# The low part of channel-mix group 5, ahead of the cast of y

## The chip, the cores and the metric

The kernel runs on one core of a Trainium2 chip. The metric is the device time of one execution in microseconds (us), as the median of several runs.

## The reference

Two networks read the same normalised tokens and their results are added to the input.

```python
xn = layernorm(x)                                   # x: 8 sequences x 512 tokens x 256 channels, float32
x1 = ln(xn, ln1);  xm = mix(x1)                     # mix: token, its neighbours, per channel weights
k  = exp(min(xm @ Wk.T, 60));  v = xm @ Wv.T;  r = xm @ Wr.T
y_t = (a + eu*k_t*v_t) / (b + eu*k_t);  a = ed*a + k_t*v_t;  b = ed*b + k_t      # a scan over the tokens
x2 = x1 + (sigmoid(r) * y) @ Wo.T                   # time mix
x3 = ln(x2, ln2);  xm = mix(x3)
out1 = x3 + sigmoid(xm @ Fr.T) * (square(relu(xm @ Fk.T)) @ Fv.T)                # channel mix, hidden width 1024
logits = rmsnorm(xn) @ router.T                     # 16 experts; each takes its 256 best of 4096 tokens
out2 = mean over the experts of a token, weighted by softmax gates, of fc2(gelu(fc1(token)))
return x + out1 + out2
```

## The kernel before

Channels lie on the 128 partitions in two halves, so one sequence of 512 tokens is a tile of 128 x 2 x 512. The eight sequences (batches) are worked off one after the other. The first part normalises all tokens and works out the router's logits; then come passes b = 1 to 7 (`passes`), and then the 16 experts.

Pass b does the scan and the output projection of the time mix of batch b, the channel mix of batch b - 1 behind it, and the projections of batch b + 1. Beside this, VectorE searches the value at which each expert's list is cut: in the passes 1 to 6 (`search and not tail`) it counts logits above a candidate (`count`), TensorE adds the counts up over the partitions (`step_total`), and VectorE decides (`decide`), five times a pass. Pass 7 (`tail`) finishes the lists in another way.

Products are made from two parts of each number: a high part in a rounded format and a low part, which is the number less its high part. For the hidden layer of the channel mix there are 8 groups f of 128 rows. TensorE multiplies for group f (L275 to L277), ScalarE makes relu (L655), the high part (L657) and the square itself (L658), and VectorE subtracts: `hidden_low(b - 1, f)`, L1268. TensorE then multiplies both parts by the second weights (`hidden_out`, L890, L891 and, for the low part, L894). ScalarE begins group f only when the low part of group f - 2 is done, since it uses that buffer again.

For y, VectorE makes the high part by a cast (L1336), and GpSimd the low part by a subtraction (`y_low`, through the helper at L461). TensorE's `attention_out` multiplies first transposes (L960), then the high part (L966, L967), then, behind a wait for GpSimd, the low part (L972). VectorE's `norm2` begins with statistics of the result (L1386), small operations (L1149 and on), with `ffn_end` (L1369) among them; ScalarE then writes z2 (L664), and TensorE transposes it (L988). In between TensorE does hidden groups 6 and 7, the keys of the next batch (L860 and on) and the transposes of x4 (L980). ScalarE (L674, L675, L677) and VectorE (`mix`, L1259, L1261, L1262) go on from the transposes of z2.

`mix` is called twice a pass: mix 1 prepares batch b + 1 behind the scan, mix 2 the channel mix. Behind each, ScalarE casts (L610, one instruction for each half of the channels) and GpSimd subtracts each half (L461). In the first part of the kernel GpSimd does four more such subtractions, for the weights.

Every engine works off its own instructions in the order of the program text; semaphores order the engines among each other. VectorE's order in a pass is written out by hand: `wkv` with low parts 0 to 5 and decisions 0 to 3, mix 1, low parts 6 and 7, `norm2`, clamp of the keys, a count, the output of the batch before, mix 2, decision 4, the scan of the keys (L1275). The order on GpSimd in a pass is: low half of y, two halves for mix 1, a power for `norm2`, two halves for mix 2.

Of the kernel before, what the change touches and what calls it, by code (L numbers as in the profile page):

```python
# [55 lines left out]
def build(nc, x, params, w_proj, w_fk, w_fv, router_w, router_b, fc1, fc1_b, fc2, fc2_b, const, bits_i, bits_f, out):  # L56
# [4 lines left out]
    with ctx:  # L61
# [248 lines left out]
        def after(eng, signal, value):  # L310

            if not (isinstance(value, int) and value <= 0):
                eng.wait_ge(signal, value)
# [31 lines left out]
        def last_of(i, n):  # L345
            return isinstance(i, int) and i == n - 1
# [790 lines left out]
        def _(dve):  # L1137
# [42 lines left out]
            def second_variance(g):  # L1180
                s = of_batch(g)
                dve.wait_ge(rstd_ready, g + 1)
                ch.link(V.tensor_tensor(stat[:, 8, s], stat[:, 7, s], stat[:, 4, s], ALU.mult))
                ch.link(V.tensor_tensor(stat[:, 8, s], stat[:, 8, s], stat[:, 4, s], ALU.mult))
                V.tensor_scalar(stat[:, 5, s], stat[:, 8, s], EPS, None, ALU.add).then_inc(var2_ready, 1)

            def scales(g):
                s = of_batch(g)
                dve.wait_ge(rstd2_ready, g + 1)
                ch.link(V.tensor_tensor(stat[:, 8, s], stat[:, 4, s], stat[:, 6, s], ALU.mult))  # L1190
                tell(dve, V.scalar_tensor_tensor(stat[:, 9, s], stat[:, 0, s], -1.0, stat[:, 8, s], ALU.mult, ALU.mult), scales_ready, g + 1)
# [47 lines left out]
            def count():  # L1239
                V.tensor_scalar(junk[:, :], xs[:, :], cand[:, 0:1].bitcast(F32), None, ALU.is_ge, ALU.add,  # L1240
                                accum_out=cnt[:, 0:1]).then_inc(cnt_ready, 1)

            def decide(b, i):

                s = (b - 1) * STEPS + i
                dve.wait_ge(total_done, s + 2)
                o = K_[:, 1, 0:1] if i == STEPS - 1 else V_[:, 0, 0:1]
                ins = V.tensor_scalar(rej[:, :], o, sgn[:, 2:3], bit_f[:, bass.ds(s, 1)], ALU.is_lt, ALU.mult)
                if i >= STEPS - 2:
                    tell(dve, ins, total_read, 2 * b + i - (STEPS - 2))  # L1250
                else:
                    ch.link(ins)
                ch.link(V.tensor_scalar(cand[:, 0:1], rej[:, :], bit_i[:, bass.ds(s + 1, 1)], cand[:, 0:1],  # L1253
                                        ALU.bitwise_xor, ALU.bitwise_xor))
# [9 lines left out]
            def hidden_low(b, f):  # L1264
                dve.wait_ge(hh_ready, b * HF + f + 1)
                if f >= 3:
                    after(dve, h_used, b * HF + f - 2)
                V.tensor_tensor(hl[f % 3], hr[f % 2][:, :], hh[f % 3].bitcast(F32), ALU.subtract).then_inc(hl_ready, 1)  # L1268
# [5 lines left out]
            def scan(state, c, v):  # L1274
                ch.step(V.tensor_tensor_scan(state[:, c, 1:T + 1], decay[:, c:c + 1].to_broadcast([P, T]), v[:, c, :], 0.0, ALU.mult, ALU.add))  # L1275
# [6 lines left out]
            def wkv(b, search):  # L1282
                tail = last_of(b, NSEQ)
                dve.wait_ge(v_done, b + 1)
                ch.link(V.tensor_tensor(kv, ek, O_[:, :, :], ALU.mult))  # L1285
                if search:
                    count()
                for c in range(CC):
                    scan(ap, c, kv)
                if search:  # L1290
                    hidden_low(b - 1, 0)
                else:
                    second_variance(2)
                for c in range(CC):
                    ins = V.scalar_tensor_tensor(den[:, c, :], ek[:, c, :], first[:, c:c + 1], bp[:, c, 0:T], ALU.mult, ALU.add)  # L1295
                ins.then_inc(den_ready, 1)
                if search:
                    decide(b, 0)
                    if tail:
                        hidden_low(b - 1, 1)  # L1300
                        threshold()
                    else:
                        count()
                        hidden_low(b - 1, 1)
                ch.join()
                for c in range(CC):
                    ch.step(V.scalar_tensor_tensor(num[:, c, :], kv[:, c, :], first[:, c:c + 1], ap[:, c, 0:T], ALU.mult, ALU.add))
                if search:
                    hidden_low(b - 1, 2)
                if search and not tail:  # L1310
                    decide(b, 1)
                    count()
                ch.join()
                if not search:
                    scales(2)
                    V.memset(warm[:, 0:1], 0.0).then_inc(scales_used, 1)
                dve.wait_ge(den_ready, b + 1)
                dve.wait_ge(recip_ready, b + 1)
                ch.step(V.tensor_tensor(den, den, rcp, ALU.mult))  # L1319
                dve.wait_ge(th_ready, b + 1)  # L1320
                ch.step(V.scalar_tensor_tensor(num, th, 1.0, num, ALU.add, ALU.mult))
                if search:
                    hidden_low(b - 1, 3)
                ch.join(behind=1)
                ch.step(V.scalar_tensor_tensor(den, den, 2.0, rcp, ALU.subtract, ALU.mult))  # L1325
                if tail:
                    hidden_low(b - 1, 4)
                    choose()
                    hidden_low(b - 1, 5)
                elif search:  # L1330
                    decide(b, 2)
                    count()
                    hidden_low(b - 1, 4)
                ch.join()
                ch.link(V.scalar_tensor_tensor(kv, num, -0.5, den, ALU.mult, ALU.mult))  # L1335
                V.tensor_copy(y_h[:, :, :], kv).then_inc(y_ready, 1)  # L1336
                if tail:
                    hidden_low(b - 1, 6)
                    positions()
                elif search:  # L1340
                    decide(b, 3)
                    hidden_low(b - 1, 5)

            def choose():

                dve.wait_ge(tail_psum, 1)
                ch.step(V.tensor_scalar(sgn[:, 4:5], V_[:, 1, 0:1], -1.0, float(CAP), ALU.mult, ALU.add))
                ch.link(V.tensor_copy(sgn[:, 5:6], V_[:, 1, 5:6]))
                ch.link(V.tensor_tensor_scan(eqpre, ones, eq, sgn[:, 5:6], ALU.mult, ALU.add))
                ch.link(V.scalar_tensor_tensor(mt, eqpre, sgn[:, 4:5], eq, ALU.is_le, ALU.mult))  # L1350
                ch.link(V.tensor_tensor(mask, mt, gt, ALU.add))
                tell(dve, V.tensor_scalar(pre, mask, 1.0, None, ALU.mult, ALU.add, accum_out=cnt[:, 0:1]), tail_cnt, 2)

            def positions():

                dve.wait_ge(tail_psum, 2)
                tell(dve, V.tensor_copy(sgn[:, 6:7], V_[:, 1, 0:1]), total_read, 2 * (NSEQ - 1))
                ch.link(V.tensor_tensor_scan(pre, ones, mask, sgn[:, 6:7], ALU.mult, ALU.add))
                ch.link(V.tensor_tensor(pos, pre, mask, ALU.mult))
                tell(dve, V.tensor_scalar(pos, pos, -1.0, None, ALU.add), tail_cnt, 3)  # L1360
# [34 lines left out]
            def threshold():  # L1395

                ch.link(V.tensor_scalar(sgn[:, 3:4], cand[:, 0:1].bitcast(F32), sgn[:, 1:2], None, ALU.mult))
                ch.step(V.memset(sgn[:, 7:8], 1.0))
                ch.step(V.tensor_scalar(gt, xsel[:, :], sgn[:, 3:4], None, ALU.is_gt, ALU.add, accum_out=cnt[:, 0:1]))
                tell(dve, V.tensor_scalar(eq, xsel[:, :], sgn[:, 3:4], None, ALU.is_equal, ALU.add, accum_out=cnt[:, 1:2]), tail_cnt, 1)  # L1400
# [40 lines left out]
            bn(7)  # L1441
            first_variance(2)
            wkv(0, False)
            dve.wait_ge(xm1_lo, CC)
            mix1(1, 1)
# [205 lines left out]
```

## Time and profile before

| | |
|---|---|
| time, median of 3 runs | 648.45 us (647.11 to 648.62) |
| the profiled execution | 647.76 us, span 645.9 us |
| TensorE matmul busy (PE) | 571.4 us, 88% |
| VectorE busy (DVE) | 532.4 us, 82% |
| ScalarE busy (ACT) | 413.6 us, 64% |
| GpSimd busy (POOL) | 215.3 us, 33% |

The profile lists one execution. Busy time counts an engine's instructions; PEld is TensorE's weight load, which runs beside its matmuls. A row of a timeline has the start in us from the start of the span, the duration in us, the engine, the line of the program, the operation, what it writes and reads, and how many instructions were merged into the row. In brackets stands for how long the engine was idle ahead of it, and whose work ended that. Instructions of one engine overlap a little at their ends.

### The profile page before, as it was taken

The page shows a single profiled execution, that of the slowest core. Times are in us where ns is not written, and L with a number is a line of the kernel's source. Part 1 is how long each engine was busy: PE and PEld are TensorE (multiplying, and loading weights), DVE is VectorE, ACT ScalarE, POOL GpSimd, SP SyncE. Part 2 cuts the span into 40 slices and gives each one's busy share as a digit, 9 for nine tenths or more (in the row PEclk, how much of TensorE's full clock was granted, in tenths as well). Part 3 has the DMA queues.
Part 4 walks back from the last instruction along what each step waited for, and adds up shares of the span by engine and source line. Part 5 has one row for each costly group of instructions (what it writes and reads, how often), then busy time and mean ns, then how long its engine had stood idle before and what let it go on. Part 6 is the DMA issues. An engine that isn't in the chain of part 4 may idle for free.

```text
span 645.9 us, 10480 instructions
## 1 busy us (share of the span) xinstructions
PE 571.4 (88%) x3426; PEld 483.9 (75%) x3426; DVE 532.4 (82%) x914; ACT 413.6 (64%) x666; POOL 215.3 (33%) x159
## 2 busy tenths in 40 slices
PE   1647799898998998999989996899999999999991
PEld 0422567776877877877778774568999999999991
DVE  5788449899898898998997999957888898898860
ACT  3297739568678495695685744625777777777650
POOL 1436210321221303203213112041566656656443
PEclk9977899999999999999999997999999999999997
DMA  7542210010000100100101002528568878878612
GB/s 268 190 164 71 71 53 2 1 66 1 33 32 0 65 0 0 65 0 0 65 0 49 17 1 70 191 48 335 171 196 259 232 201 266 220 200 284 202 25 32
DMA packets 36277, 66.97 MB, mean 104 GB/s; under 512 B 7456, under 2 KB 30240, under 8 KB 31776
## 3 DMA queue, kind: packets, MB, share of 16 engines
q1 hardware_dynamic: 29856, 57.79, 26.3%
q0 software_dynamic: 6144, 8.65, 7.3%
q10 hardware_dynamic: 256, 0.26, 0.2%
q8 instruction: 11, 0.18, 0.1%
q14 instruction: 10, 0.08, 0.0%
HBM read 53.59 MB, written 13.11 MB: 103 GB/s over the span
## 4 chain that ended last, share of the span: by engine, by line
PE 44%; DVE 30%; issue 10%; ACT 8%; DMA 3%; POOL 2%; DVEq 1%; SPq 1%; ACTq 0%; POOLq 0%
PE pair L275 9%; PE pair L277 9%; PE pair L276 9%; DVE rounded L1268 5%; DVE arena L1275 5%; PE pair L847 2%; PE pair L894 2%; DVE arena L1295 1%; ACT arena L570 1%; DVE cand L1253 1%; DVE arena L1319 1%; DVE arena L1335 1%; DMA arena<-in_w_proj 1%; DVE arena L1325 1%; DVE arena L1285 1%
## 5 line engine op out<-in xcount | busy, mean ns | idle before, releaser
L275 PE MATMUL pair<-rounded 128*128 128x256 f32 (+1 forms) x640 | 200.9, 314 | 0.2 <-DVE rounded L1529 0.2
L277 PE MATMUL pair<-rounded 128*128 128x256 f32 (+1 forms) x640 | 195.4, 305 | 0.0
L276 PE MATMUL pair<-rounded 128*128 128x256 f32 (+1 forms) x640 | 195.2, 305 | 0.0
L461 POOL TENSOR_TENSOR rounded<-arena,rounded 128x512 fp32r<-128x512 f32 (+1 forms) x44 | 73.2, 1680 | 269.2 <-DVE rounded L1336 158.7
L275 PEld LDWEIGHTS pair<-rounded 128*128 128x128 f32 x640 | 122.6, 191 | 5.4 <-issue 1.4
L277 PEld LDWEIGHTS pair<-rounded 128*128 128x128 f32 x640 | 122.4, 191 | 5.5
L276 PEld LDWEIGHTS pair<-rounded 128*128 128x128 f32 x640 | 122.6, 192 | 5.0 <-issue 1.0
L777 ACT ACTIVATE arena<-pair,arena 128x256 f32<-128x256 f32 x128 | 53.6, 471 | 51.3 <-PE pair L277 51.3
L528 POOL DMA_INDIRECT y<-arena,idx_s x30 | 63.5, 2116 | 16.6 <-POOL idx_s L524 12.1
L860 PE MATMUL pair<-rounded 128*128 128x512 f32 x128 | 54.9, 429 | 11.1 <-ACT rounded L610 10.6
L861 PE MATMUL pair<-rounded 128*128 128x512 f32 x128 | 52.7, 412 | 0.0
L1275 DVE TENSOR_TENSOR_SCAN arena<-decay,arena 128x512 f32<-128x512 f32 x32 | 50.1, 1607 | 2.0 <-ACT arena L620 1.7
L1268 DVE TENSOR_TENSOR rounded<-h,rounded 128x512 fp32r<-128x512 f32 x56 | 46.9, 846 | 1.3 <-DVE cand L1253 1.2
L655 ACT ACTIVATE h<-pair 128x512 f32<-128x512 f32 x56 | 32.6, 583 | 22.7 <-DVE rounded L1268 16.4
L894 PE MATMUL pair<-rounded 128*128 128x512 f32 x112 | 37.3, 415 | 10.2 <-DVE rounded L1268 9.6
L1539 DVE TENSOR_TENSOR rounded<-arena,rounded 128x512 fp32r<-128x512 f32 x64 | 44.3, 693 | 2.2
L516 POOL DMA_INDIRECT arena<-token_rows,idx_g x32 | 39.8, 1243 | 17.8 <-POOL idx_g L512 12.0
L1543 DVE SCALAR_TENSOR_TENSOR rounded<-zT,prm,rounded 128x1024 fp32r<-128x1024 f32 x32 | 40.9, 1281 | 5.2 <-ACT rounded L758 5.2
L890 PE MATMUL pair<-rounded 128*128 128x512 f32 x112 | 44.0, 393 | 0.0
L891 PE MATMUL pair<-rounded 128*128 128x512 f32 x112 | 43.8, 391 | 0.0
L1538 DVE CAST rounded<-arena 128x512 fp32r<-128x512 f32 x64 | 28.7, 448 | 18.3 <-ACT arena L777 18.1
L758 ACT ACTIVATE rounded<-zT,prm 128x1024 fp32r<-128x1024 f32 x32 | 36.7, 1149 | 7.0 <-DMA zT<-in_fc 7.0
(211 smaller groups left out, 1165.2 us busy)
## 6 DMA issues: line engine op xcount, KB each, us to landing
zT<-in_fc SPq DMA_DIRECT2D x32, 1024.0 KB, 7.5
zT<-in_x SPq DMA_DIRECT2D x16, 256.0 KB, 4.3
token_rows<-arena SPq DMA_DIRECT2D x8, 512.0 KB, 3.1
y<-arena SPq DMA_DIRECT2D x8, 512.0 KB, 2.9
arena<-in_x SPq DMA_DIRECT2D x7, 512.0 KB, 3.4
arena<-in_fc_b SPq DMA_DIRECT2D x16, 128.0 KB, 4.7
arena<-in_w_proj SPq DMA_DIRECT2D x1, 1280.0 KB, 8.0
arena<-in_w_fk SPq DMA_DIRECT2D x1, 1024.0 KB, 6.5
```

The source lines that it names most:

```text
L275: nc.tensor.matmul(o, wh, xh, start=start, stop=False)
L276: nc.tensor.matmul(o, wh, xl, start=False, stop=False)
L277: return nc.tensor.matmul(o, wl, xh, start=False, stop=stop)
L461: G.tensor_tensor(lo, v, hi.bitcast(F32), ALU.subtract).then_inc(done, 1)
L528: G.indirect_dma_start(out=out, out_offset=bass.IndirectOffsetOnAxis(ap=idx_s[:, k, h:h + 1], axis=0), in_=yg[k][:, h, :], in_offset=None, ...
L777: last = A.activation(he[fp % 2][:, i, :], V_[:, fp % 2, i * CAP:(i + 1) * CAP], ACT.Gelu, bias=b1f[:, bass.ds(e * FF + 2 * fp + i, 1)])
L860: M.matmul(pair[:, m, :], wproj_h[:, w, c, o], x_h[:, c, :], start=(c == 0), stop=False)
L861: M.matmul(pair[:, m, :], wproj_l[:, w, c, o], x_h[:, c, :], start=False, stop=False)
L894: last = M.matmul(O_[:, m, :], wfv_h[:, f, m * P:(m + 1) * P], hl[f % 3], start=False, stop=(f == HF - 1))
L1268: V.tensor_tensor(hl[f % 3], hr[f % 2][:, :], hh[f % 3].bitcast(F32), ALU.subtract).then_inc(hl_ready, 1)
L1275: ch.step(V.tensor_tensor_scan(state[:, c, 1:T + 1], decay[:, c:c + 1].to_broadcast([P, T]), v[:, c, :], 0.0, ALU.mult, ALU.add))
L1539: V.tensor_tensor(he_l[fp], he[fp % 2], he_h[fp].bitcast(F32), ALU.subtract).then_inc(hel_ready, 1)
```

## The change

In the passes with a search and no tail, the low part of group 5 is issued ahead of the cast of y. It was issued behind decision 3, as the last step of `wkv`.

```diff
                 ch.join()
                 ch.link(V.scalar_tensor_tensor(kv, num, -0.5, den, ALU.mult, ALU.mult))
+                if search and not tail:
+                    hidden_low(b - 1, 5)
                 V.tensor_copy(y_h[:, :, :], kv).then_inc(y_ready, 1)
                 if tail:
                     hidden_low(b - 1, 6)
                     positions()
                 elif search:
                     decide(b, 3)
-                    hidden_low(b - 1, 5)
```

## Rows read from the trace of the kernel before

**Rows 1.** Chain of waits, 225 to 275 us: start, us, engine, what, line.
```profile
261.82 0.78 ACT arena L674
```
**Rows 2.** Sums of waits, 90 to 372 us: total us, times, longest.
```profile
PE pair L894 <- DVE rounded L1268: 9.6, 6, 1.6
```
**Rows 3.** Timeline of VectorE in pass 4.
```profile
245.39 0.69 DVE L1336 CAST rounded<-arena 128x1024 fp32r<-128x1024 f32 x1
...
246.87 2.21 DVE L1268 TENSOR_TENSOR rounded<-h,rounded 128x512 fp32r<-128x512 f32 x1 [0.19 <-DVE cand L1253]
249.00 0.74 DVE L1259 SCALAR_TENSOR_TENSOR arena<-arena,shift 128x512 f32<-128x512 f32 x1
...
250.44 0.75 DVE L1262 SCALAR_TENSOR_TENSOR arena<-arena,prm 128x512 f32<-128x512 f32 x1
251.11 1.29 DVE L1268 TENSOR_TENSOR rounded<-h,rounded 128x512 fp32r<-128x512 f32 x2
253.65 1.42 DVE L1386 BATCH_NORM_STATS2 st<-pair 128x6 f32<-128x256 f32 x4 [1.25 <-PE pair L972]
255.11 0.53 DVE L1149 TENSOR_TENSOR sm<-st 128x4 f32<-128x4 f32 x1
255.56 0.15 DVE L1150 TENSOR_TENSOR sm<-st 128x4 f32<-128x4 f32 x1
...
256.46 1.22 DVE L1369 SCALAR_TENSOR_TENSOR arena<-arena,pair 128x1024 f32<-128x1024 f32 x1
```
**Rows 4.** Timeline of GpSimd in the same pass.
```profile
246.16 2.37 POOL L461 TENSOR_TENSOR rounded<-arena,rounded 128x1024 fp32r<-128x1024 f32 x1 [20.41 <-DVE rounded L1336]
253.09 2.53 POOL L461 TENSOR_TENSOR rounded<-arena,rounded 128x512 fp32r<-128x512 f32 x2 [4.56 <-ACT rounded L610]
```
**Rows 5.** Timeline of ScalarE in the same pass.
```profile
243.54 0.62 ACT L658 ACTIVATE h<-h 128x512 f32<-128x512 f32 x1
...
249.19 0.60 ACT L655 ACTIVATE h<-pair 128x512 f32<-128x512 f32 x1 [2.66 <-DVE rounded L1268]
...
252.40 1.14 ACT L610 ACTIVATE rounded<-arena 128x512 fp32r<-128x512 f32 x2
257.79 1.93 ACT L664 ACTIVATE arena<-pair,sm 128x256 f32<-128x256 f32 x4 [4.26 <-DVE sm L1393]
```
**Rows 6.** Timeline of TensorE's matmuls in the same pass.
```profile
246.22 0.39 PE L277 MATMUL pair<-rounded 128*128 128x512 f32 x1
...
249.13 0.73 PE L894 MATMUL pair<-rounded 128*128 128x512 f32 x2 [1.62 <-DVE rounded L1268]
...
252.49 1.12 PE L972 MATMUL pair<-rounded 128*128 128x256 f32 x8
...
256.19 0.39 PE L860 MATMUL pair<-rounded 128*128 128x512 f32 x1
...
258.92 0.27 PE L980 MATMUL pair<-cst,arena 128*128 128x128 f32 x1
...
260.66 1.04 PE L988 MATMUL pair<-cst,arena 128*128 128x128 f32 x8
```
**Rows 7.** Timelines of VectorE and GpSimd, ahead of the passes and behind them.
```profile
49.25 6.91 POOL L461 TENSOR_TENSOR rounded<-arena,rounded 128x512 fp32r<-128x512 f32 x4 [0.69 <-DVE warm L1316]
52.75 2.28 DVE L1321 SCALAR_TENSOR_TENSOR arena<-arena 128x1024 f32<-128x1024 f32 x1
59.80 2.84 DVE L1261 SCALAR_TENSOR_TENSOR arena<-arena,shift 128x512 f32<-128x512 f32 x1
81.10 0.75 DVE L1262 SCALAR_TENSOR_TENSOR arena<-arena,prm 128x512 f32<-128x512 f32 x1
81.15 3.07 POOL L461 TENSOR_TENSOR rounded<-arena,rounded 128x512 fp32r<-128x512 f32 x2 [10.20 <-ACT rounded L610]
...
395.74 1.86 DVE L1262 SCALAR_TENSOR_TENSOR arena<-arena,prm 128x512 f32<-128x512 f32 x1
395.79 1.27 POOL L461 TENSOR_TENSOR rounded<-arena,rounded 128x512 fp32r<-128x512 f32 x1 [6.43 <-ACT rounded L610]
```

## The prediction

> **What bounds the kernel now.** I read the chain of waits first, over one pass of the batch loop, then the sums of waits, and then the timelines of the engines in that pass. The passes repeat alike, so all times below are those of the pass between 225 and 270 us. The chain leaves VectorE at the group-5 low part; from there it runs through TensorE to the transposes of z2, and through ScalarE (L674, [rows 1]) back to VectorE's mix. The wait of TensorE's L894 for a low part comes 6 times, 9.6 us in all [rows 2]: once in each of passes 1 to 6, and these are the passes in which the moved line runs. The row on VectorE shows why it waits: the low part of group 5 takes 2.21 us, while two others of its shape take 1.29 together [rows 3]. GpSimd's subtraction for y holds 246.16 to 248.53 [rows 4], and the low part ends at 249.08, 0.55 later. Behind it stand TensorE (1.62 us idle, [rows 6]) and ScalarE's last relu (2.66 us idle, [rows 5]).
>
> **How the two engines exclude each other.** Rows before the loop show it with the same operations. Four subtractions on GpSimd run beside three VectorE operations with two SBUF inputs; L1321 then takes 2.28 us [rows 7] where L1369, of this kind and length, takes 1.22 [rows 3]. 6.91 us for four is 1.73 each, against 1.26 in the pair of [rows 4]. So one waits for the other in turn. Behind the y subtraction before the loop, mix L1261 took 2.84 us [rows 7]; its like L1259 takes 0.74 [rows 3]. An operation that waited on VectorE ends 0.55 us behind GpSimd's end (248.53 to 249.08). A half that waited on GpSimd ends 1.11 us behind VectorE's end: [rows 7] has VectorE to 81.85 and GpSimd's two halves to 84.22, which is 2.37, less 1.26 for the second.
>
> **The change, part by part.**
> 1. The low part of group 5 starts where the cast of y started, at 245.39 [rows 3]. Its input is there (ScalarE's second square of group 5 ends 244.16, [rows 5]), and its buffer is free, since ScalarE asked for the same release ahead of that square. GpSimd is idle, so it costs half of the 1.29 pair, 0.69, with 0.60 to the next start (1.29 less 0.69). It ends 246.08. It issues no DMA; the queues it passes are VectorE's alone.
> 2. The cast of y and decision 3 start 0.60 later. GpSimd's y subtraction moves from 246.16 to 246.76 and ends 249.13. TensorE needs it only in the last third of the attention output, L972, which comes at 252.49 less the 1.77 of point 4, 250.72 [rows 6]: 1.6 us of cover, so this costs nothing; without it, it would cost rival D's price.
> 3. Mix L1259 now comes where the low part stood, 246.87 plus 0.60 = 247.47, and so inside the y subtraction. It ends at 249.13 + 0.55 = 249.68. Before it ended 249.74 [rows 3]. VectorE as an engine wins nothing: the wait has only changed its owner.
> 4. TensorE no longer stalls: L894 of group 5 at 249.13 less 1.77 = 247.36 (the 1.62 idle, and 0.15 for the weight load that then runs ahead, a guess between 0 and 0.2). Attention output follows; its tokens, read by VectorE's statistics at 253.65, would be there at 251.88.
> 5. ScalarE's relu of group 7 starts behind its matmul (246.22 plus some 0.43, [rows 6]) at 246.65 in place of 249.19, so the casts L610 could start at 249.86 in place of 252.40 [rows 5]. The first needs L1259 (249.68). GpSimd's first half for the next batch then asks at 250.55 (0.69 behind L610, as 252.40 to 253.09 in [rows 4, 5]).
> 6. This is a new meeting. L1262 starts at 249.68 + 0.70 = 250.38 [rows 3], 0.17 ahead of GpSimd, and ends 251.13. Then in turn: GpSimd half to 252.24, low part 6 to 252.79, second half to 253.90, low part 7 to 254.45. Before, low part 7 ended at 252.40. So 2.05 us are lost here, where 1.77 had been won.
> 7. What is late next is norm 2: its statistics start at about 254.37, 0.72 later than 253.65. But L1149 had waited there too (0.53 against 0.15 for its like, [rows 3]), as GpSimd's halves ended only at 255.62; now they end at 253.90, and 0.37 comes back. So everything behind the statistics is 0.35 late: z2 on ScalarE runs 257.79 + 0.35 to 260.07 [rows 5].
> 8. TensorE's transposes of z2 began at 260.66 [rows 6], though z2 was ready at 259.72: they waited for key projection and x4 tokens. Now hidden group 7 ends at about 255.1 and key at 257.8 (256.19 to 258.92 is 2.73); x4 waits for L1369, 256.46 + 0.35 + 1.22 = 258.05, and takes 1.74, to 259.84. z2 is later: 260.07 + 0.05. The transposes start at 260.12, and **0.54 us** is the gain of a pass. ScalarE's L674, mix 2, the receptance and GpSimd's xm2 halves follow them, and all move alike.
>
> **The sum.** 6 x 0.54 = 3.2 us. The profiled execution took 647.76 us around a span of 645.9, 0.69 below the median 648.45 and inside the runs (647.11 to 648.62). So 644.5 for an execution like the profiled one, and on the median **645.2 us**. The disputed price is the new meeting of points 6 and 7. From below it costs nothing: 1.77 a pass, 10.6 us (rival C). From above the halves run together (0.20 more, rival B) and nothing of L1149's 0.37 comes back: 0.54 less 0.57, the gain gone, 648.6. I take the turn-by-turn value, since it is what the rows with the same operations show.
>
> **The rivals.**
> A, GpSimd asks first. In point 6 the order hangs on 0.17 us. With recorded starts 0.05 apart VectorE won once (81.10 against 81.15: L1262 undisturbed at 0.75) and lost once (395.74 against 395.79: 1.86) [rows 7]. If GpSimd gets in ahead of L1262, its half runs to 251.8, L1262 to 252.4, low part 6 to 253.0, low part 7 unhindered to 253.6. The statistics start at 253.5, norm 2 is 0.5 earlier than before, TensorE sets the pace again (key 254.9, transposes 259.4): 1.26 a pass, 7.6 us, 640.9. For it: small errors in points 3 and 5 decide. Against: 0.17 is over three times what parted the two rows.
> The Trainium skill (SBUF — State Buffer, "SBUF: two separate sides") says that whichever of the two starts first keeps the shared ports for its whole instruction. The row at 395.74 differs, so recorded starts do not settle so close a race; by the rule alone the sum stands at 3.2 us.
> B, the halves run together. If GpSimd's second half follows the first without letting low part 6 in, both low parts end 254.65 in place of 254.45; a gain of 0.34, 2.0 us, 646.4. Against it is the first group of [rows 7].
> C, no meeting at all: only the measured subtraction suffers, mixes do not. Gain 1.77, 10.6 us, 637.8. L1261 at 2.84 speaks against it.
> D, slower: the y subtraction starves. If it came after L1259 had begun (later than 247.5), and VectorE, back to back, kept it out until low part 7 had ended (247.47 + 1.44 to L1262 + 0.67 to the pair + 1.29 = 250.87, [rows 3]), it would end at 250.87 + 2.22 (2.37 less the 0.15 by which a waited half is shorter) = 253.09. L972 would start at about 253.1 in place of 252.49, and everything behind it 0.6 late: 6 x 0.6 = 3.6 us, 652.0. It decides only if GpSimd answers the cast 0.7 us slower than 245.39 to 246.16 shows.
>
> **How the numbers follow.** Forecast 0.57 (own range 643.3 to 647.0, from 0.25 us a pass in points 4 to 8), A 0.17, B 0.13, C 0.03, D 0.10. I take 0.3%, 1.9 us, as what a measurement of this kernel can tell. Faster: 0.48 of the forecast, A and C: 0.68. Same: the forecast's low end and most of B: 0.21. Slower: D and a rest: 0.11. The range takes in A and a null result: 640.3 to 649.2.
>
> **What would show it.** Right: moved low part near 0.69 us, L894 of group 5 without idle; L1259 at some 2.2 us behind GpSimd; low parts 6 and 7 at 1.7 each; statistics starting without a wait for TensorE; transposes of z2 waiting for L664. L1262 at 1.9 would be A; mixes at 0.75 would be C. Wrong: the idle of L894 gone while the transposes of z2 come no earlier behind the cast of y than 260.66 less 245.39 less 0.60, or L972 waiting for GpSimd.

## The result, and the profile after

The changed kernel took 641.73 us on the median of 4 runs (639.98 to 642.75), against 648.26 us for the kernel before in the same comparison: a ratio of 0.9899, 95% interval 0.9873 to 0.9926. That is 6.5 us less. The forecast's sum was 3.2 us, rival A's 7.6 us. In a second comparison (e8 below) the same changed kernel took 643.18 us against 648.1, which is 4.9 us less. The span of the profiled execution went from 645.9 to 640.9 us.

The passes of the changed kernel are of two kinds. Measured from cast to cast of y, they take 42.69, 42.67, **43.60**, 42.67 and 42.64 us, where the kernel before had 43.8 (the casts of [rows 3] and of the next pass, 245.39 to 289.20). The long one is pass 3. First VectorE in pass 4, which is one of the short ones.

```profile
242.58 1.22 DVE L1335 SCALAR_TENSOR_TENSOR arena<-arena 128x1024 f32<-128x1024 f32 x1
243.99 0.69 DVE L1268 TENSOR_TENSOR rounded<-h,rounded 128x512 fp32r<-128x512 f32 x1 [0.19 <-DVE arena L1335]
244.60 0.69 DVE L1338 CAST rounded<-arena 128x1024 fp32r<-128x1024 f32 x1
...
246.02 2.28 DVE L1259 SCALAR_TENSOR_TENSOR arena<-arena,shift 128x512 f32<-128x512 f32 x1
...
249.00 1.89 DVE L1262 SCALAR_TENSOR_TENSOR arena<-arena,prm 128x512 f32<-128x512 f32 x1
250.81 1.28 DVE L1268 TENSOR_TENSOR rounded<-h,rounded 128x512 fp32r<-128x512 f32 x2
252.01 1.41 DVE L1387 BATCH_NORM_STATS2 st<-pair 128x6 f32<-128x256 f32 x4
253.46 0.17 DVE L1149 TENSOR_TENSOR sm<-st 128x4 f32<-128x4 f32 x1
```

The moved low part takes 0.69 us where it took 2.21 [rows 3], and the mix L1259 now takes 2.28: the wait for GpSimd has changed its owner. L1262 takes 1.89, which the prediction named as the sign of rival A; low parts 6 and 7 are undisturbed, and L1149 no longer waits. Pass 3, the long one, differs from L1262 on:

```profile
198.99 1.22 DVE L1335 SCALAR_TENSOR_TENSOR arena<-arena 128x1024 f32<-128x1024 f32 x1
...
202.43 2.27 DVE L1259 SCALAR_TENSOR_TENSOR arena<-arena,shift 128x512 f32<-128x512 f32 x1
204.62 0.74 DVE L1261 SCALAR_TENSOR_TENSOR arena<-arena,shift 128x512 f32<-128x512 f32 x1
205.40 0.75 DVE L1262 SCALAR_TENSOR_TENSOR arena<-arena,prm 128x512 f32<-128x512 f32 x1
206.07 3.47 DVE L1268 TENSOR_TENSOR rounded<-h,rounded 128x512 fp32r<-128x512 f32 x2
209.46 1.41 DVE L1387 BATCH_NORM_STATS2 st<-pair 128x6 f32<-128x256 f32 x4
...
215.21 1.09 PE L988 MATMUL pair<-cst,arena 128*128 128x128 f32 x8
```

Here L1262 is free, and low parts 6 and 7 together take 3.47 us for 1.28. The last row is TensorE's first transposes of z2 in that pass. GpSimd's timeline has both passes (the counterpart of [rows 4]):

```profile
201.77 2.38 POOL L461 TENSOR_TENSOR rounded<-arena,rounded 128x1024 fp32r<-128x1024 f32 x1 [21.18 <-DVE rounded L1338]
205.45 3.54 POOL L461 TENSOR_TENSOR rounded<-arena,rounded 128x512 fp32r<-128x512 f32 x2 [1.29 <-ACT rounded L610]
...
245.37 2.38 POOL L461 TENSOR_TENSOR rounded<-arena,rounded 128x1024 fp32r<-128x1024 f32 x1 [21.18 <-DVE rounded L1338]
249.04 1.29 POOL L461 TENSOR_TENSOR rounded<-arena,rounded 128x512 fp32r<-128x512 f32 x1 [1.30 <-ACT rounded L610]
251.62 1.62 POOL L461 TENSOR_TENSOR rounded<-arena,rounded 128x512 fp32r<-128x512 f32 x1 [1.29 <-ACT rounded L610]
```

L1262 and GpSimd's first half start within 0.05 us in both passes (205.40 and 205.45; 249.00 and 249.04). The durations tell who was let in first: in pass 3 L1262 is undisturbed and GpSimd's halves are drawn out to 3.54, so VectorE was first; in pass 4 the half has its 1.29 and L1262 is drawn out, so GpSimd was first. TensorE in pass 4, to be held against [rows 6]:

```profile
244.67 0.39 PE L277 MATMUL pair<-rounded 128*128 128x512 f32 x1
...
245.82 0.62 PE L894 MATMUL pair<-rounded 128*128 128x512 f32 x2
...
249.07 1.12 PE L972 MATMUL pair<-rounded 128*128 128x256 f32 x8
...
251.54 0.73 PE L894 MATMUL pair<-rounded 128*128 128x512 f32 x2 [0.41 <-DVE rounded L1268]
```

From the last matmul of group 7 to L894 of group 5 there were 2.91 us (246.22 to 249.13); now 1.15. The stall is gone, 1.76 us. A smaller one has come, for low part 6, which stands behind the delayed L1262. The sums of waits over the passes, 90 to 372 us, say the same: L894 now waits 2.9 us, against 9.6 in [rows 2]. ScalarE's second cast, L610, now waits for the delayed L1262:

```profile
PE pair L894 <- DVE rounded L1268: 2.9, 7, 0.5
ACT rounded L610 <- DVE arena L1262: 10.6, 6, 2.0
```

### The profile page after: what moved, and what is told of

The parts are those of the page before. It is cut to its first block, busy times and chain, and to the rows that moved or that the text cites. A ratio compares the mean times of both kernels' runs of the same rounds, so it can differ in the third digit from the quotient of the medians.

```text
span 640.9 us, 10486 instructions
## 1 busy us (share of the span) xinstructions
PE 573.7 (90%) x3426; PEld 484.1 (76%) x3426; DVE 538.9 (84%) x914; ACT 415.1 (65%) x666; POOL 216.1 (34%) x159
## 4 chain that ended last, share of the span: by engine, by line
PE 39%; DVE 32%; issue 14%; ACT 8%; DMA 2%; POOL 2%; DVEq 1%; SPq 0%; ACTq 0%; POOLq 0%
PE pair L275 9%; PE pair L277 9%; PE pair L276 9%; DVE arena L1275 5%; DVE rounded L1268 4%; DVE arena L1261 2%; DVE arena L1295 1%; ACT arena L570 1%; DVE cand L1253 1%; DVE arena L1335 1%; DVE arena L1325 1%; DVE arena L1285 1%; DVE arena L1319 1%; PE pair L988 1%; DVE arena L1307 1%
## 5 line engine op out<-in xcount | busy, mean ns | idle before, releaser
L461 POOL TENSOR_TENSOR rounded<-arena,rounded 128x512 fp32r<-128x512 f32 (+1 forms) x44 | 75.7, 1731 | 257.9 <-DVE rounded L1338 163.2
L275 PEld LDWEIGHTS pair<-rounded 128*128 128x128 f32 x640 | 122.6, 192 | 5.6 <-issue 1.4
L276 PEld LDWEIGHTS pair<-rounded 128*128 128x128 f32 x640 | 122.6, 192 | 5.2 <-issue 1.0
L277 PEld LDWEIGHTS pair<-rounded 128*128 128x128 f32 x640 | 122.3, 191 | 5.5
L891 PE MATMUL pair<-rounded 128*128 128x512 f32 x112 | 43.8, 391 | 0.0
L1268 DVE TENSOR_TENSOR rounded<-h,rounded 128x512 fp32r<-128x512 f32 x56 | 40.0, 722 | 1.3 <-DVE arena L1335 1.1
L894 PE MATMUL pair<-rounded 128*128 128x512 f32 x112 | 37.5, 416 | 3.5 <-DVE rounded L1268 2.9
L860 PEld LDWEIGHTS pair<-rounded 128*128 128x128 f32 x128 | 25.4, 199 | 18.8 <-ACT rounded L610 7.6
```

Source lines behind the costliest of these rows:

```text
L275: nc.tensor.matmul(o, wh, xh, start=start, stop=False)
L276: nc.tensor.matmul(o, wh, xl, start=False, stop=False)
L277: return nc.tensor.matmul(o, wl, xh, start=False, stop=stop)
L461: G.tensor_tensor(lo, v, hi.bitcast(F32), ALU.subtract).then_inc(done, 1)
L860: M.matmul(pair[:, m, :], wproj_h[:, w, c, o], x_h[:, c, :], start=(c == 0), stop=False)
```

## The experiments

Two theories were set against each other. **T**: the gain is the end of L894's stall, less what mix 1 gives back by taking turns with GpSimd; and whether L1262 or GpSimd's first half is first decides between two lengths of a pass, 42.65 and 43.60 us. **R**: only the stall and the lateness of y count, the race decides nothing, and pass 3 is an accident of something else. All ratios are to the kernel before on the same chip; its median was 647.64 us for the first four runs and 648.1 us for the others.

| run | median, us | ratio, 95% interval | passes, us |
|---|---|---|---|
| e1_gpsimd_first | 640.85 | 0.9894 (0.9879 to 0.9910) | 42.64 to 42.68 |
| e2_vector_first | 646.23 | 0.9979 (0.9968 to 0.9989) | 43.55 to 43.60 |
| e3_cast_then_low5 | 644.11 | 0.9942 (0.9923 to 0.9961) | 43.21 to 43.22 |
| e4_no_y_subtraction | 638.12 | 0.9849 (0.9831 to 0.9866) | 42.27 to 42.31 |
| e5_low5_in_the_link | 645.52 | 0.9965 (0.9951 to 0.9978) | 43.29 to 43.32 |
| e6_low6_at_the_cast | 639.30 | 0.9870 (0.9847 to 0.9892) | 42.26 to 42.35 |
| e7_both | 639.42 | 0.9860 (0.9834 to 0.9885) | 42.05 to 43.99 |
| e8_changed_again | 643.18 | 0.9925 (0.9904 to 0.9946) | 42.64 to 43.55 |

The passes are five intervals each, from cast to cast of y. The edits of e1, e2, e3, e5 and e6 are to the changed kernel, that of e4 is to the kernel before; only the lines that matter are shown.

**The race, forced for GpSimd.** One tiny copy ahead of L1262, in mix 1 of the passes:

```diff
                 ch.link(V.scalar_tensor_tensor(xm[:, 1, :], src[:, 1, 0:T], shift[:, 1:2], u[:, 1, :], ALU.mult, ALU.add))
+                if later:
+                    ch.link(V.tensor_copy(pad[:, 0:1], bit_i[:, 0:1]))
```

> One tiny VectorE copy with a wait for its end stands ahead of L1262 in mix 1, so that L1262 comes some 0.2 us later and GpSimd's first half of the next batch gets ahead of it in every pass. Theory T (turns at the shared ports, and a race of L1262 with GpSimd's first half decides): all six passes at 42.65 us, 6.8 us below before (about 641.5 on the median), with L1262 at 1.7 to 1.9 us and low parts 6 and 7 undisturbed, about 0.9 us below the profiled changed kernel's sum of six passes. Theory R (only the stall of L894 counts, the race does not): a little slower than the changed kernel, by 6 x 0.2 = 1.2 us, and passes of both kinds as there.

All passes are of the short kind, and the time is 6.8 us below before, which is T's number. An instruction more on VectorE, and no pass is long. The timeline of VectorE, where L1265 is the former L1262 and L1271 the low parts, and then GpSimd's first half, 0.14 us ahead of L1265:

```profile
247.95 0.15 DVE L1264 COPY pad<-bit_i 128x1 int32<-128x1 int32 x1
248.14 1.70 DVE L1265 SCALAR_TENSOR_TENSOR arena<-arena,prm 128x512 f32<-128x512 f32 x1
249.77 1.28 DVE L1271 TENSOR_TENSOR rounded<-h,rounded 128x512 fp32r<-128x512 f32 x2
```
```profile
248.00 1.30 POOL L462 TENSOR_TENSOR rounded<-arena,rounded 128x512 fp32r<-128x512 f32 x1 [1.29 <-ACT rounded L611]
```

**The race, forced for VectorE.** Two tiny activations on ScalarE ahead of its cast of mix 1:

```diff
                     if f == HF - 1:
                         table_of_exp()
+                        for i in range(2):
+                            A.activation(pad[:, i:i + 1], prm[:, FIRST, 0:1], ACT.Exp)
```

> Two tiny ScalarE activations stand ahead of its cast of mix 1, so that the cast and GpSimd's first half come 0.15 to 0.3 us later and L1262 gets ahead of it in every pass. Nothing else waits for ScalarE there. T: all six passes like the third of the changed kernel, 43.60 us, low parts 6 and 7 together near 3.5 us; only 1.2 us below before, 647.1. R: ScalarE has 1.9 us of slack behind that cast, so the time of the changed kernel, 641.7.

All passes are long, and only 1.4 us are gained. So 0.13 us (GpSimd is idle for 1.42 us ahead of the half, 1.29 in the changed kernel), caused on an engine that stands idle behind that cast, take back 5.4 of e1's 6.8 us, and R falls. Here is VectorE and then GpSimd in one pass; 0.17 to 0.21 us between the starts were enough for VectorE in all six passes:

```profile
251.42 0.75 DVE L1265 SCALAR_TENSOR_TENSOR arena<-arena,prm 128x512 f32<-128x512 f32 x1
252.08 3.48 DVE L1271 TENSOR_TENSOR rounded<-h,rounded 128x512 fp32r<-128x512 f32 x2
```
```profile
251.59 3.42 POOL L462 TENSOR_TENSOR rounded<-arena,rounded 128x512 fp32r<-128x512 f32 x2 [1.42 <-ACT rounded L611]
```

**The low part behind the cast.** The same move, but one place further on:

```diff
-                if search and not tail:
-                    hidden_low(b - 1, 5)
                 V.tensor_copy(y_h[:, :, :], kv).then_inc(y_ready, 1)
+                if search and not tail:
+                    hidden_low(b - 1, 5)
```

> The low part of group 5 stands right behind the cast of y instead of ahead of it: y and its high part are not late, and GpSimd's subtraction waits only for the low part. T: the subtraction ends 0.38 earlier than in the changed kernel, L1262 comes 0.4 to 0.5 us ahead of GpSimd's first half and always wins; so low parts 6 and 7 are blocked in all passes, 0.64 us a pass, 3.8 us below before, 644.5: slower than the changed kernel although y is earlier. R: y, its low part and mix 1 come 0.4 earlier, so 6 x 0.4 = 2.4 us below the changed kernel, 639.3.

It is 3.5 us below before, beside T's 3.8. The times alone do not separate it from the changed kernel, whose two ratios are 0.9899 and 0.9925 (e8, its interval overlaps this one). The passes do: though y is earlier here, every pass takes 43.2 us, where most of the changed kernel's take 42.65. Its timeline has L1262 well ahead of GpSimd (which starts at 249.95), and the low parts blocked:

```profile
244.65 0.69 DVE L1336 CAST rounded<-arena 128x1024 fp32r<-128x1024 f32 x1
245.25 0.68 DVE L1268 TENSOR_TENSOR rounded<-h,rounded 128x512 fp32r<-128x512 f32 x1
...
249.43 0.75 DVE L1262 SCALAR_TENSOR_TENSOR arena<-arena,prm 128x512 f32<-128x512 f32 x1
250.10 3.47 DVE L1268 TENSOR_TENSOR rounded<-h,rounded 128x512 fp32r<-128x512 f32 x2
```

**The cause of the stall, by itself.** The kernel before, with the subtraction for y's low part cut to one column of each half. The rest of the low part is zero, so this kernel leaves out part of y's precision:

```diff
-                low(y_l[:, :, :], kv, y_h[:, :, :], y_ready, b + 1, y_lo)
+                low(y_l[:, :, 0:1], kv[:, :, 0:1], y_h[:, :, 0:1], y_ready, b + 1, y_lo)
...
+            G.memset(y_l[:, :, :].bitcast(F32), 0.0)
```

> The kernel before, with GpSimd subtracting only one column of y's low part (the rest of that low part is set to zero once and stays so). T: the moved line's old place costs nothing then; low part 5 takes 0.69 us behind decision 3, L894 waits some 0.1 us, and a pass is 1.5 us shorter: some 9 us below before, 639. If the 1.6 us stall of L894 came from something else than GpSimd's subtraction (late squares, decision 3): no change beyond 1 us.

Measured: 9.5 us less. The low part at its old place takes 0.69 us and so does not need to be moved:

```profile
244.32 0.69 DVE L1269 TENSOR_TENSOR rounded<-h,rounded 128x512 fp32r<-128x512 f32 x1 [0.19 <-DVE cand L1254]
244.93 0.74 DVE L1260 SCALAR_TENSOR_TENSOR arena<-arena,shift 128x512 f32<-128x512 f32 x1
```

From the last matmul of group 7 to the low part's matmuls TensorE takes 1.41 us (243.66 to 245.07), where it took 2.91 before, and no wait of theirs for a low part is left in the sums. So the stall came from GpSimd's y subtraction.

**Earlier is slower.** The low part is issued while L1335 still runs:

```diff
-                ch.link(V.scalar_tensor_tensor(kv, num, -0.5, den, ALU.mult, ALU.mult))
+                ch.step(V.scalar_tensor_tensor(kv, num, -0.5, den, ALU.mult, ALU.mult))
                 if search and not tail:
                     hidden_low(b - 1, 5)
+                ch.join()
```

> As the changed kernel, but the low part of group 5 is issued ahead of the wait for the end of L1335 rather than behind it, so that it needs no gap of 0.19 us and overlaps the end of L1335. T: cast of y, y subtraction and mix 1 come 0.3 to 0.45 earlier, and so L1262 comes 0.3 us or more ahead of GpSimd's first half and wins in every pass: passes of about 43.2 us, 3.5 us below before, some 2.5 us slower than the changed kernel. R: 6 x 0.3 = 1.8 us faster than the changed kernel.

The gap is gone (the low part starts at 243.76, 1.13 behind L1335's start at 242.63, where the changed kernel has 1.41), and the kernel is 2.3 us slower than the changed one beside it (e8), where T had 2.5. It is 2.6 us below before, where T had 3.5; its pass of 43.3 lies 0.1 above T's 43.2.

```profile
248.76 0.75 DVE L1262 SCALAR_TENSOR_TENSOR arena<-arena,prm 128x512 f32<-128x512 f32 x1
249.43 3.48 DVE L1268 TENSOR_TENSOR rounded<-h,rounded 128x512 fp32r<-128x512 f32 x2
```

**A version in which the race costs nothing.** Low part 6 goes to the cast as well, so that only low part 7 is left behind mix 1:

```diff
                 elif search:
+                    hidden_low(b - 1, 6)
                     decide(b, 3)
...
-                if more:
-                    hidden_low(b - 1, 6)
                 hidden_low(b - 1, 7)
```

> As the changed kernel, but low part 6 stands right behind the cast of y, ahead of decision 3. Its squares are ready there. T: it costs y's subtraction 0.37 us (which has slack on TensorE), leaves only low part 7 to meet GpSimd's halves, and then both orders of the race end alike: TensorE no longer waits for low part 6, all passes near 42.2 us, 9.6 us below before, 638.0. Against T: if mix 1, 0.37 later, sets the pace itself, 42.65 + 0.37 = 43.0 us a pass, 643.

639.3 us against 643.2 for the changed kernel in the same comparison, and all passes at 42.3. L1262 lost the race in four of the six passes and won it in two, and the passes are equally long. Pass 4, and then L1262 and low part 7 of pass 3:

```profile
243.60 0.68 DVE L1268 TENSOR_TENSOR rounded<-h,rounded 128x512 fp32r<-128x512 f32 x1
...
245.02 2.05 DVE L1259 SCALAR_TENSOR_TENSOR arena<-arena,shift 128x512 f32<-128x512 f32 x1
...
247.77 1.88 DVE L1262 SCALAR_TENSOR_TENSOR arena<-arena,prm 128x512 f32<-128x512 f32 x1
249.57 0.68 DVE L1268 TENSOR_TENSOR rounded<-h,rounded 128x512 fp32r<-128x512 f32 x1
...
205.52 0.75 DVE L1262 SCALAR_TENSOR_TENSOR arena<-arena,prm 128x512 f32<-128x512 f32 x1
206.19 1.78 DVE L1268 TENSOR_TENSOR rounded<-h,rounded 128x512 fp32r<-128x512 f32 x1
```

**Both edits** of the two last runs together:

> Both: low part 5 ahead of the wait for L1335, low part 6 right behind the cast. T: VectorE is 0.3 earlier than in the kernel with low part 6 alone, but TensorE sets the pace there, so a gain of 0 to 0.2 us a pass over it: 637 to 638. If VectorE still set the pace: 6 x 0.3 less, 636.2.

The median is the same as without the earlier low part 5. Passes of 42.05 to 42.72 stand beside one of 43.99. In that one a new race was lost: the squares of group 6 came 0.26 us late for low part 6, and y's subtraction had started at 159.13, ahead of it. So low part 6 waited for GpSimd.

```profile
159.31 2.75 DVE L1268 TENSOR_TENSOR rounded<-h,rounded 128x512 fp32r<-128x512 f32 x1 [0.26 <-ACT h L658]
```

Neither number of the expectation, 637 to 638 nor 636.2, was reached.

**The changed kernel once more:**

> The changed kernel again, unaltered. T: between 640.8 (all passes with GpSimd first) and 646.2 (none), near 641.7, with passes of 42.65 and 43.60 us in another mixture than the five and one seen, as starts 0.05 us apart fall either way. R: five passes of the one length and the third of the other, as before.

Again short and long passes, but now L1262 won in passes 2 and 6; pass 1 and pass 2:

```profile
120.23 1.89 DVE L1262 SCALAR_TENSOR_TENSOR arena<-arena,prm 128x512 f32<-128x512 f32 x1
...
162.91 0.75 DVE L1262 SCALAR_TENSOR_TENSOR arena<-arena,prm 128x512 f32<-128x512 f32 x1
```

The third pass is nothing special. What a pass takes depends on who is first: GpSimd was first in five passes of six in the first profile and in four of six here. The time of 643.2 us is 1.5 above T's 641.7. The whole times of the two profiled executions do not show it (642.75 and 642.73 us): from the first cast of y to the last this one took 0.8 us longer (115.84 to 375.39 against 115.64 to 374.37), and what stands behind took 1.1 less, for a reason that stays open.

## Why the prediction was right or wrong

The measured 641.7 lies within the range and near rival A (640.9), not at the forecast (645.2); the second measurement, 643.2, lies between the two. The range held because it took in rival A. The order of events that was forecast came in one pass of six in the first profile and in two of six in e8, so the mechanism of most passes is the rival's.

- Points 2, 3 and 4 held in their mechanism. The y subtraction is hidden (it ends at 247.75, L972 starts at 249.07, so 1.3 us of cover for 1.6 reckoned), L1259 waits for it, and L894's stall is gone: 1.76 us measured, 1.77 reckoned. That these two agree to 0.01 is luck, as 0.15 of the 1.77 was a guess.
- **Point 1 failed, in its size.** The low part was to cost 0.60 us and to start where the cast had started. It starts 0.19 us behind the end of L1335, where the cast had 0.04 (in the trace before, L1335 runs from 244.13 to 245.35, as the row below has it, and the cast from 245.39). The row for it was there: the same instruction had 0.19 us behind decision 3 [rows 3]. So the cast came 0.76 late, not 0.60 (2.02 behind L1335's start, 1.26 before).

```profile
244.13 1.22 DVE L1335 SCALAR_TENSOR_TENSOR arena<-arena 128x1024 f32<-128x1024 f32 x1
```

- **Point 6 failed by this.** Mix 1 and L1262 came some 0.15 us later than reckoned, while GpSimd's first half hung on ScalarE and came only 0.04 later (6.46 us behind L1335's start, 6.42 reckoned; point 5 left it 0.18 of slack). The lead of L1262 over GpSimd shrank from the 0.17 of the sum to 0.04 or 0.05, and at that distance GpSimd was first in five passes of six. Run e2 restored the 0.17, and VectorE won six of six. With the gap counted, the sum would have had a lead of 0.02, and the two rows at 0.05 in [rows 7] said of such a lead that it falls either way. They understate it: in the ten traces GpSimd was first in 35 of 44 meetings with such a lead.
- Points 7 and 8 held for the order that was forecast: low parts 6 and 7 in 3.47 us (3.40 reckoned), L1149 without its wait. The transposes of z2 start 16.22 us behind L1335's start (215.21 less 198.99) against 16.53 before (260.66 less 244.13): 0.31 gained of 0.54. 0.15 of the difference is point 1, 0.07 the low parts. The pass won 0.2 in all. Most of the last 0.1 was lost in the transposes themselves: ScalarE's L674 starts 1.22 us behind their start in pass 3 (216.43 less 215.21), 1.16 before (261.82 less 260.66).
- Rival A's 1.26 a pass was measured as 1.1 to 1.2 (42.64 to 42.69 against 43.8). TensorE waited 0.41 for low part 6, as A's time for the keys allowed (254.9, where 1.77 off 256.19 would be 254.4), and e6 removed that wait. Little of what is missing is point 1's: L894 of group 6 starts 8.96 us behind L1335's start (251.54 less 242.58), and A has low part 6 ended at 8.87 (253.0 less 244.13). From that L894 to the keys TensorE then took 1.95 us (251.54 to 253.49), for 1.81 before (254.38 to 256.19); why stays open.
- The sum of the profile: one pass won 0.2 and five 1.13, 5.9 us, while the span shrank by 5.0. The first cast of y was 1.72 us later than before (115.64 against 113.92), of which the change explains 0.76. The rest stands ahead of the first moved line; one instruction there, L1262, lost its own race this time (1.87 us at 81.41, for 0.75 in [rows 7]). In the ten traces it was undisturbed only in before and e5; there the first cast came 55.4 and 55.5 us behind the cast ahead of the loop, in the other eight 56.7 to 57.7. In e3, which has low part 5 behind the cast, it came 1.3 us later than before all the same. So a lost race ahead of the loop goes with about 1 us; it was not forced, and that it is the cause is not shown.
- Rivals B, C and D did not occur: the turns are as in [rows 7], mixes do wait, and GpSimd answered the cast in 0.77 us as before (244.60 to 245.37).
- The chance of 0.57 for the forecast against 0.17 for A was too sure for an order that hung on 0.17 us, when a single gap of 0.15 between instructions had been left out.

## What to carry to other kernels

Where two engines shut each other out for whole instructions, moving one instruction out of the way hands the wait to the next one; follow the turns until an instruction comes that does not take part, and count what is gained only there. Where an order hangs on less than 0.2 us, look for the gaps that the moved instruction brings along, and prefer an arrangement in which both orders end alike, as in e6 (639.3 us, the same length for every pass).

## What the runs showed of the hardware

The Trainium skill (SBUF — State Buffer, "SBUF: two separate sides") says that of a VectorE operation with two SBUF inputs and a GpSimd operation that reads SBUF the one that starts first keeps the shared ports for its whole instruction. The runs agree where the recorded starts are 0.14 us or more apart: VectorE, 0.17 or more ahead, was first in 18 passes of 18 (e2, e3 and e5), and GpSimd, 0.14 ahead, in six of six (e1). At 0.04 to 0.05 the recorded start does not tell who is first: in the changed kernel L1262 was recorded ahead in every pass and lost in nine of the twelve profiled. Over all ten traces, with the meetings ahead of the loop and in pass 7, it lost in 35 of 44. Whether an engine asks for the ports at its recorded start is not shown.

The same code at the same distance falls now this way and now that, from pass to pass and ahead of the loop from execution to execution (81.10 and 81.41). A pass of the changed kernel is 0.9 to 1.0 us longer for it (43.55 and 43.60 against 42.64 to 42.69), and with all six passes on one side or the other the times were 640.85 (e1) and 646.23 us (e2).
